# Edge attributes turned by VectorE (DVE) instead of TensorE, four buffers per stage, attribute loads from SyncE

### What does this kernel compute?

```python
Q, K, V = x @ Wq + bq, x @ Wk + bk, x @ Wv + bv          # 12500 x 96, 8 heads of 12
E = edge_attr @ We + be                                  # 412500 x 96
score = exp(clip((K[src] * Q[dst] / sqrt(12) * E).sum(-1), -5, 5))   # per edge and head
wV = segment_sum(V[src] * score, dst);  Z = segment_sum(score, dst)
out = layernorm(x + wV / (Z + 1e-6))
```

### What does the change do?

The four TensorE transposes of a chunk and ScalarE's copy of their result are replaced by one DVE transpose, which turns each 32 x 32 block by itself. For that the attributes are loaded in blocks: three DMAs for four chunks, each of pieces of 32 floats (128 B), where the rows were loaded in pieces of 1,536 B. Edges now lie on partitions in another order, so the source indices are loaded once at the start, turned by TensorE, and kept as a table from which ScalarE copies the indices of four chunks at a time. The tiles of each stage have four buffers; the attributes have a ring of 16 chunks and are loaded eight chunks ahead. TensorE projects a chunk in its own step; ScalarE and DVE prepare selections and turned attributes four steps ahead. Destinations are loaded by ScalarE's queue, attributes by SyncE's.

```diff
+DEPTH = 4
+SQ = 32
+EA_RING = 16
+EA_GROUP = 4
...
+        def load_edges(engine, s, g):
...
+            parts = [(s * CHUNK, g * EA_GROUP, whole)] + ([(E - CHUNK, g * EA_GROUP + whole, 1)] if whole < count else [])
+            for edge, slot, chunks in parts:
+                for k in range(0, D, SQ):
+                    engine.dma_start(ea[k:k + SQ, slot:slot + chunks, :].rearrange("i c (b f) -> i (c b) f", f=SQ),
+                                     edge_attr[bass.ds(edge, chunks * CHUNK), k:k + SQ].rearrange(
+                                         "(b i) f -> i b f", i=SQ)).then_inc(ea_in[g], 16)
...
-                sp.wait_ge(pe_step, s - HALF + PROJ_LAG)
+            def half_round(s, h, g, bases):
+
+                sp.wait_ge(pe_step, s - HALF)
                 sp.sem_inc(loads_allowed, 1)
-                load_edges(s, h)
-                load_destinations(s, h)
...
+                if not isinstance(s, int) or s + EA_AHEAD < C:
+                    sp.wait_ge(ea_turned, s + EA_AHEAD - EA_RING + EA_GROUP)
+                    load_edges(sp, s + EA_AHEAD, g)
+            sp.wait_ge(src_turned, NJ)
+            load_edges(sp, 0, 0)
+            sp.wait_ge(dst16_stored, 32)
+            load_edges(sp, EA_GROUP, 1)
             for h in range(2):
-                load_destinations(h * HALF, h)
+                load_destinations(sp, h * HALF, h)
 
             def store_queries(b, u):
...
+            pool.wait_ge(src_in, 32)
+            nc.gpsimd.tensor_copy(src_nat, src_nat.bitcast(I32)).then_inc(src_float, 1)
...
+                    for g in range(G):
+                        last = nc.tensor.transpose(bank[6 + j % 2][:, g * NQ:(g + 1) * NQ],
+                                                   src_nat[:, j * CHUNK + g * P:j * CHUNK + (g + 1) * P], ident[0:NQ, 0:NQ])
+                    last.then_inc(src_turned, 1)
...
+                    pe.wait_ge(ea_turned, s + 1)
+                    for g in range(G):
+                        nc.tensor.matmul(e_ps[v][:, g * D:(g + 1) * D], eaT[:, v, g * P:(g + 1) * P],
                                          w_e[:, :], start=True, stop=True)
...
-                    nc.scalar.copy(eaT[0:D, u % 2, :], eaT_ps[u % 2][0:D, :]).then_inc(eaT_copied, 1)
...
+                    if w % HALF == HALF - 1 and (not isinstance(t, int) or t + HALF + 1 < C):
+                        load_destinations(act, t + HALF + 1, w // HALF)
...
+                if not isinstance(s, int) or t < C:
+                    w = (u + DEPTH) % EA_RING
+                    if w % EA_GROUP == 0:
+                        landed_edges(dve, t, w)
+                    nc.vector.transpose(eaT[0:D, v, :], ea[:, w, :]).then_inc(ea_turned, 1)
```

More of the change, by code:

```diff
@@ L39, in at_least, with run_steps @@
         engine.wait_ge(sem, value)
-def run_steps(engine, step, chunks, lag, round_values=None, from_round=0, unroll=RING, ahead=0):
+def run_steps(engine, step, chunks, lag, round_values=None, lead=0, unroll=RING, ahead=0):
     rounds = (chunks - 1 - ahead) // unroll
-    if from_round == 0:
-        for s in range(unroll):
-            step(s, s, None)
+    for s in range(-lead, unroll):
+        step(s, s % unroll, None)
     with engine.Fori(1, rounds) as i:
@@ L89, in gnn_kernel @@
     EPS_LN = 1e-5
-    assert NQ * NJ == FULL and FULL == C - 1 and NP * TILES == N and DUP % G == 0
+    assert NQ * NJ == FULL and FULL == C - 1 and NP * TILES == N
     BATCHES = TILES // BATCH
@@ L93, in gnn_kernel @@
     assert N_PAD < 1 << 15 and SEL <= P
-    assert CHUNK <= 512 and BATCH * max(DZ, NP) <= 512 and NQ * G <= 512 and BATCH % 2 == 0
+    assert G * D + WIN <= 512 and D % SQ == 0 and P % SQ == 0 and BATCH * max(DZ, NP) <= 512 and NQ * G <= 512 and BATCH % 2 == 0
     kv_dram = nc.dram_tensor("kv_table", (N, 2 * D), F32)
@@ L118, in gnn_kernel @@
         w_e = sb("w_e", [DA, D])
-        x_in = sb("x_in", [P, 4, BATCH, D])
-        kv_out = sb("kv_out", [P, 4, BATCH, 2 * D])
+        kv_mem = sb("kv_mem", [P, RING * G * 2 * D])
+        kv = kv_mem[:, :].rearrange("p (c g d) -> p c g d", g=G, d=2 * D)
+        x_in = kv_mem[:, 0:4 * BATCH * D].rearrange("p (u j d) -> p u j d", j=BATCH, d=D)
+        kv_out = kv_mem[:, 4 * BATCH * D:12 * BATCH * D].rearrange("p (u j d) -> p u j d", j=BATCH, d=2 * D)
+        ea_mem = sb("ea_mem", [P, EA_RING * CHUNK])
+        ea = ea_mem[0:D, :].rearrange("p (c e) -> p c e", e=CHUNK)
+        src_nat = ea_mem[0:NQ, 0:NJ * CHUNK]
+        dst16 = ea_mem[0:NQ, NJ * CHUNK:NJ * CHUNK * 3 // 2].bitcast(I16)
+        q_out = ea_mem[:, NJ * CHUNK * 3 // 2:NJ * CHUNK * 3 // 2 + 2 * BATCH * PARTS * D].bitcast(BF16).rearrange(
+            "p (u j k d) -> p u j k d", j=BATCH, k=PARTS, d=D)
         q_rest = sb("q_rest", [P, 2, BATCH, D])
-        q_out = sb("q_out", [P, 4, BATCH, PARTS, D], BF16)
         pad_rows = sb("pad_rows", [N_PAD - N, PARTS * D], BF16)
@@ L173, in gnn_kernel @@
         bank = [ctx.enter_context(nc.psum_tensor(f"bank{i}", [P, 512], F32)) for i in range(8)]
-        eaT_ps, e_ps, q_ps, sum_ps = bank[0:2], bank[2:4], bank[4:6], bank[6:8]
+        e_ps = [bank[i][:, 0:G * D] for i in range(DEPTH)]
+        sum_ps = [bank[i][0:DZ, G * D:G * D + WIN] for i in range(DEPTH)]
+        q_ps = bank[DEPTH:2 * DEPTH]
         iota_made = sem("iota_made")
@@ L183, in gnn_kernel @@
         dst_in = sem("dst_in")
+        src_in = sem("src_in")
+        src_end_in = sem("src_end_in")
+        src_float = sem("src_float")
+        src_turned = sem("src_turned")
+        src_made = sem("src_made")
         ends_in = sem("ends_in")
@@ L213, in gnn_kernel @@
         acc_zeroed = sem("acc_zeroed")
-        ea_in = [sem(f"ea_in{i}") for i in range(2)]
+        ea_in = [sem(f"ea_in{i}") for i in range(EA_RING // EA_GROUP)]
         dst_b_in = [sem(f"dst_b_in{i}") for i in range(2)]
         q_win_in = [sem(f"q_win_in{i}") for i in range(RING)]
-        src_idx_in = [sem(f"src_idx_in{i}") for i in range(IDX_RING // IDX_GROUP)]
+        src_copied = sem("src_copied")
         loads_allowed = sem("loads_allowed")
@@ L360, in _ @@
                 load_x(sp, b, b)
-            for s in range(0, IDX_AHEAD, IDX_GROUP):
-                load_sources(sp, s, s)
             sp.wait_ge(pad_zeroed, 1)
@@ L415, in _ @@
                 load_queries(u, first_bases[u])
-            rounds = (C - 1) // RING
-            with sp.Fori(1, rounds) as i:
[L418 to L422, removed]
+            for g in range(2, EA_RING // EA_GROUP):
+                load_edges(sp, g * EA_GROUP, g)
+            for h in range(2):
+                half_round(RING + h * HALF, h, h, load_bases(sp, RING)[h * HALF:(h + 1) * HALF])
+            rounds = (C - 1 - EA_AHEAD - EA_GROUP) // EA_RING
+            with sp.Fori(1, rounds) as i:
+                for k in range(2):
+                    bases = load_bases(sp, i * EA_RING + k * RING)
+                    for h in range(2):
+                        g = (2 * k + h + EA_AHEAD // EA_GROUP) % (EA_RING // EA_GROUP)
+                        half_round(i * EA_RING + k * RING + h * HALF, h, g, bases[h * HALF:(h + 1) * HALF])
+            for s in range(rounds * EA_RING, C, HALF):
+                half_round(s, s // HALF % 2, (s + EA_AHEAD) % EA_RING // EA_GROUP, None)
             sp.wait_ge(most_ready, 1)
@@ L436, in further @@
                 first_edge = first_edge_of(c)
-                sp.dma_start(ea[:, 0, :, :], edge_attr[bass.ds(first_edge, CHUNK), :].rearrange(
-                    "(p g) d -> p g d", g=G)).then_inc(f_ea_in, 16)
+                for k in range(0, D, SQ):
+                    sp.dma_start(ea[k:k + SQ, 0, :].rearrange("i (b f) -> i b f", f=SQ),
+                                 edge_attr[bass.ds(first_edge, CHUNK), k:k + SQ].rearrange("(b i) f -> i b f", i=SQ)).then_inc(f_ea_in, 16)
                 sp.dma_start(dst_b[:, 0, :], dst16_dram[bass.ds(c * CHUNK, CHUNK)].rearrange(
@@ L456, in _ @@
             sp.wait_ge(acc_added, C)
-            further_pass(sp, further, gathered)
+            further_pass(sp, further)
             def output(b, u):
@@ L533, in gather @@
             def gather(c):
-                taken(pool, f_src_in, 16)
+                taken(pool, f_src_in)
                 for g in range(G):
@@ L587, in turn_destinations, with turn_sources @@
                     at_least(pe, rel_made, j - 1)
-                    rows = dst_nat[:, j * CHUNK:(j + 1) * CHUNK].rearrange("q (p g) -> q g p", g=G)
                     for g in range(G):
-                        last = nc.tensor.transpose(bank[6 + j % 2][:, g * NQ:(g + 1) * NQ], rows[:, g, :], ident[0:NQ, 0:NQ])
+                        last = nc.tensor.transpose(bank[6 + j % 2][:, g * NQ:(g + 1) * NQ],
+                                                   dst_nat[:, j * CHUNK + g * P:j * CHUNK + (g + 1) * P], ident[0:NQ, 0:NQ])
                     last.then_inc(dst_turned, 1)
+            def turn_sources():
+                pe.wait_ge(src_float, 1)
+                for j in range(NJ):
```

(96 more changed lines are left out.)

125 lines of the change are left out of this document (44 added, 81 removed).

### What did one profiled run look like?

One profiled execution on the slowest core, in us unless ns is written; L12 is line 12 of the kernel. 1 busy time (PEld: TensorE's weight loads), 2 busy tenths in 40 slices (PEclk: granted clock), 3 DMA queues, 4 the chain that ended last, 5 costly groups with the idle time before them and its releaser, 6 DMA issues.

```text
span 4258.1 us, 72613 instructions
## 1 busy us (share of the span) xinstructions
PE 3439.9 (81%) x19972; PEld 3381.6 (79%) x19973; DVE 2057.2 (48%) x6072; ACT 1676.9 (39%) x3477; POOL 3143.3 (74%) x3274
## 2 busy tenths in 40 slices
PE   7888888888888888888888888888888888888884
PEld 7888788888877877888887888888888887787783
DVE  4644444444444444444444444444444444444446
ACT  4533333333333333333333333333333333333334
POOL 4677777777777777777777777777777777777773
PEclk8555555555555555555555555555555555555555
DMA  8555555555555555555555555555555555555553
GB/s 247 156 138 149 138 138 143 145 138 138 149 139 137 142 145 138 137 146 141 137 138 149 138 137 138 149 138 137 142 145 139 137 143 143 137 138 145 141 139 95
DMA packets 497770, 607.51 MB, mean 143 GB/s; under 512 B 256054, under 2 KB 420225, under 8 KB 497631
## 3 DMA queue, kind: packets, MB, share of 16 engines
q0 software_dynamic: 155200, 318.39, 28.8%
q1 hardware_dynamic: 233215, 281.36, 22.5%
q10 hardware_dynamic: 109330, 7.48, 1.9%
HBM read 584.51 MB, written 22.46 MB: 143 GB/s over the span
## 4 chain that ended last, share of the span: by engine, by line
POOL 63%; issue 22%; DMA 8%; DVE 4%; PE 1%; POOLq 1%; ACT 1%; DVEq 0%; SPq 0%; ACTq 0%
POOL kv L527 63%; DMA kv<-kv_table,src_idx 6%; DVE kqe L906 1%; DMA q_table<-q_out 1%; DVE msg L910 1%; ACT spare L805 0%; POOLq L39 0%; DMA out_dram<-spare 0%; DVE raw_score L917 0%; POOLq L525 0%; PE bank L579 0%; DMA spare<-in_dst_dram 0%; DVEq L298 0%; DVE oh L901 0%; DVE kqe L898 0%
## 5 line engine op out<-in xcount | busy, mean ns | idle before, releaser
L527 POOL DMA_INDIRECT kv<-kv_table,src_idx x3224 | 3093.7, 960 | 1032.4 <-issue 966.0
L635 PE MATMUL bank<-ident,ea 128*96 128x128 f32 x3224 | 1354.9, 421 | 730.8 <-DVE kqe L906 723.0
L637 PE MATMUL bank<-w_e,eaT 97*128 97x96 f32 x6448 | 1864.2, 393 | 0.7 <-DVE kqe L906 0.7
L637 PEld LDWEIGHTS bank<-w_e,eaT 97*128 97x128 f32 x6448 | 1767.8, 334 | 0.8 <-issue 0.8
L898 DVE TENSOR_TENSOR kqe<-kv,bank 128x384 f32<-128x384 f32 x806 | 446.6, 554 | 2112.6 <-DMA kv<-kv_table,src_idx 1958.7
L635 PEld LDWEIGHTS bank<-ident,ea 128*96 128x96 f32 x3224 | 808.8, 251 | 767.4 <-issue 657.4
L651 PE MATMUL bank<-oh,msg 128*104 128x32 f32 x6448 | 1253.3, 358 | 5.7 <-DVE accT L925 5.7
L651 PEld LDWEIGHTS bank<-oh,msg 128*104 128x104 f32 x6448 | 1206.4, 292 | 5.9 <-DVE msg L910 5.9
L764 ACT ACTIVATE msg<-score 128x32 f32<-128x32 f32 x806 | 184.7, 229 | 2443.7 <-DVE score L929 1735.1
L772 ACT ACTIVATE away<-dst_b,minus_id 96x512 bf16<-96x512 int16 x806 | 581.0, 721 | 0.0
L775 ACT ACTIVATE ohT<-away 96x512 bf16<-96x512 bf16 x806 | 508.3, 631 | 25.5
(11 more groups left out here) (78 smaller groups left out, 480.4 us busy)
## 6 DMA issues: line engine op xcount, KB each, us to landing
ea<-in_edge_attr_dram SPq DMA_DIRECT2D x201, 768.0 KB, 5.3
dst_b<-dst_by_chunk SPq DMA_DIRECT2D x201, 384.0 KB
kv<-kv_table,src_idx POOLq DMA_INDIRECT x3224
q_win<-q_table SPq DMA_DIRECT2D x806, 19.9 KB
kv_table<-kv_out SPq DMA_DIRECT2D x25, 336.0 KB
q_table<-q_out SPq DMA_DIRECT2D x25, 252.0 KB
spare<-in_x_dram SPq DMA_DIRECT2D x25, 168.0 KB
out_dram<-spare SPq DMA_DIRECT2D x25, 168.0 KB
```

Of the source, the lines that this page charges most:

```text
L527: pool.indirect_dma_start(kv[:, slot, g, :], None, kv_dram[:, :], bass.IndirectOffsetOnAxis(ap=src_idx[:, u, g:g + 1], axis=0)).then_inc(k ...
L635: last = nc.tensor.transpose(eaT_ps[u % 2][0:D, g * P:(g + 1) * P], ea[:, u, g, :], ident[:, :])
L637: nc.tensor.matmul(e_ps[v % 2][:, g * D:(g + 1) * D], eaT[:, v % 2, g * P:(g + 1) * P], w_e[:, :], start=True, stop=True)
```

### How fast was the old version?

| what | value |
|---|---|
| time, median of 3 | 4251.28 us (4243.85 to 4252.23) |
| the profiled execution's own time | 4260.04 us |
| its span | 4258.1 us |
| busy: TensorE / DVE / ScalarE / POOL | 81% / 48% / 39% / 74% |
| granted TensorE clock, mean | 0.512 |
| DMA moved | 607.51 MB, 143 GB/s over the span |
| chain that ended last | POOL 63%, issue 22%, DMA 8%, DVE 4% |

### Faster or slower?

The kernel now needs 0.6% more time.

The changed kernel takes 4274.09 us (median of 8 executions, 4269.63 to 4277.63), the kernel before 4249.38 us in the same comparison (8 executions). The ratio is 1.006, 95% interval 1.0049 to 1.0071: slower by 0.6%, about 25 us. The profiled execution took 4283.01 us, its span is 4281.2 us, at a mean granted clock of 0.511.

A forecast was written before the change was run, and what follows sets the result against it. POOL's gathers were taken to bound the chunks, so only the start counted: 6.5 us source indices, about 6.5 us first attributes and about 4 us turning, 4251 + 17 = 4268 us, range 4236 to 4360.

The forecast's parts named there:

- POOL's gathers bound the chunks: In the chunks: 3,224 gathers of 960 ns, each with about 0.32 us idle before it, make 4126 us; TensorE and DVE wait.
- DVE's transpose fits: In the chunks: the DVE transpose, some 0.55 to 0.75 us a chunk, fits into DVE's idle time of 1958.7 us.
- 128 B pieces cost DMA time, but do not stall the gathers: In the chunks: about 16 ns a piece, DMA engines' share from 52.5% to some 68%; POOL should seldom stall.
- The source rows add 6.5 us to the start: At the start, DMA engines 89% busy at 254 GB/s: loading 1.65 MB of source indices adds 6.5 us.
- Turning them costs 4 us: At the start: turning the source indices adds about 4 us.
- The first attributes, ahead of the query stores, add 6.5 us: At the start: attribute loads of the first eight chunks, now ahead of the query stores, add about 6.5 us.
- The strongest way to the other side: At the first message: two steps less bring it earlier, POOL's 16.8 us stall shrinks, end at 4240 us; faster given 0.18.

### Why was the prediction right?

**The forecast held.** It was 4268 us in a range of 4236 to 4360, with slower as the likeliest; 4274.09 us was measured, 24.7 us above the kernel before where 17 were forecast. The chunks were rightly left out of the sum; in the sum of the start one term was missing, and the reason given for another was not borne out. The main cause is the table of source indices that the new order of edges was given: it delays the first gather (87.3 us with it, 69.1 without), and POOL, which is held up by nothing but its own issue once the first messages are through, never makes that up. With the table alone undone, and all the rest of the change kept, the kernel took 4253.4 us, 1.0001 times the kernel before.

**POOL's gathers bound the chunks.** Right. A gather took 960 ns before and 962 after; from 200 to 4100 us POOL never stood longer than 0.3 us before a gather, as before the change. So 3,224 transposes less on TensorE (1354.9 us of its busy time), and 564.7 us more on DVE, moved the chunks by 2.6 us in 4,030, no more than the same chunks scatter from kernel to kernel.

**DVE's transpose fits.** Right: 701 ns a chunk, in the estimated 0.55 to 0.75 us.

**128 B pieces cost DMA time, but do not stall the gathers.** Right, and a little too dear. The queue that carries them had 132,480 packets in 27.5% of 16 x 400 us, 13.3 ns for one, where 16 ns were forecast for a piece; the DMA engines' share went to 63%, not 68%. With these pieces in the chunks and the table undone the kernel was as fast as before (1.0001).

**The source rows add 6.5 us to the start.** Near in size, but only in part by the way forecast. The forecast divided their bytes by the 254 GB/s of the DMA engines. The rows loaded alone, and never used, in the kernel without the table put the first gather off by 7.6 us; there TensorE stood 3.67 us for node rows, and two projections behind that wait took 2.76 us each, where the same two took 1.47 and 1.52 us without the rows. The time rose by 15.8 us (4269.2 for 4253.4), of which the later first gather explains half; the other half is open. **Turning them costs 4 us.** Right: 4.4 us out of TensorE's row of node batches.

**The first attributes, ahead of the query stores, add 6.5 us.** The size was near, the reason not borne out. From the first gather to the 33rd, which is the first to need a slot again and so waits for the first message, it took 4.7 us more than before (67.1 for 62.4), and 4.4 more with the source table undone. But moving these loads behind the stores won nothing (4277.0 us, 33rd gather at 154.0 us for 154.4). By the trace SyncE spends 9.7 us to issue the six loads ahead of the stores and 12.2 us behind them, and the query windows, for which the first chunk waits, are issued after both; that this issue time is the whole of the 4.7 us was not tried by itself.

**The missing term** is the last chunk's sources and destinations, loaded in 4 B pieces. They are 4 KB, and the forecast put them at nothing. Loaded alone, and never used, in the kernel without the table they put the first gather off by 6.7 us (75.8 for 69.1), and the kernel took 4263.1 us (1.0019 times the kernel before) where it takes 4253.4 (1.0001) without them. Of the 6.7 us, 3.7 are there when TensorE starts its first projection, for which ScalarE prepares the input behind these loads. The page of the profile counts 1,056 more packets on ScalarE's queue for these 1,024 pieces, without them and with them:

```profile
q10 hardware_dynamic: 131730, 85.94, 7.4%
```

```profile
q10 hardware_dynamic: 132786, 85.95, 7.4%
```

The Trainium skill, "DMA: Bandwidth & Descriptors", section "Rules for kernel authors", says that a transfer whose last dimension is not contiguous becomes one descriptor per element; this count agrees, but for 32 packets.

**Luck in the sum.** Against the kernel before, the 33rd gather came 19.6 us later. The three forecast terms, as measured, make 7.6 + 4.4 + 4.7 = 16.7 us, close to the 17 forecast; the pieces add 6.7, and the kernel without the table has its first gather 3.4 us earlier than the kernel before, which was not forecast either: 20.0 us in all. The two that were left out pull against each other, so the forecast came nearer than its terms deserve. The sum takes the parts as independent, which no run shows.

**Where the delay sits can be moved, and is paid all the same.** The most striking row of the changed kernel, 11.10 us for the issue of one load on ScalarE's queue, is not the cause by itself. With the pieces issued by SyncE, that issue took 1.34 us, but SyncE's issue behind them took 8.69 us where it had taken 0.34, TensorE stood 4.83 us for node rows instead, and the kernel took 4274.4 us; with the source rows issued by SyncE it took 4274.8. The same page of the Trainium skill, section "Issuing engines are not separate DMA queues", says that DMAs of all engines run on the same 16 DMA engines, and that another issuing engine saves only the time to issue; both runs agree with it.

**The strongest way to the other side**, a shorter wait for the first message through two steps less, did not come: that wait of POOL was 16.8 us before and 17.25 after.

**What stays open:** a few microseconds in the chunks. The stretch from the 33rd gather to the last took 4029.5 us before, 4032.1 after, and 4022, 4023 and 4031 in three kernels that differ from each other in the start alone. With the source rows loaded alone and unused, the span was 17.1 us longer than without them, and 9.4 of these lie there; no run shows why. Each of these stretches is read from a single execution.

### What carries over to other kernels?

When one engine issues nearly without a wait from its first gather to its last, work moved between the other engines is worth nothing, as here, and what is added ahead of its first instruction is added to the end: read a change first for what it puts there. A table made once at the start can cost more than small loads spread over the run, as here, where the gathers cannot begin while it is made and the chunks have room in the DMA engines. Before a held-up issue is called the cause, take it away alone: here the time stayed, since the wait moved to the data and to the other queue. And a sum that comes out is checked term by term, for two missing terms can hide each other.

### What was not expected of the hardware?

A long hold of an issue came with the small pieces, and only beside the source rows. The edge weights' issue on ScalarE's queue took 1.22 us behind the source rows, 0.94 us behind the 4 B pieces, and 11.10 us behind both; with the rows issued by SyncE it was still held, 7.20 us. With the pieces issued by SyncE it took 1.34 us, and SyncE's store behind them 8.69 us. In the kernel without the table, where that store stands behind two loads of 16 B pieces, it took 3.80 us, and 7.54 us with the source rows loaded by ScalarE. What holds a queue there is not shown.

A wait of TensorE in the middle of its work cost twice. In the kernel without the table, with the source rows loaded all the same, it stood 3.67 us for node rows, and the granted clock, 1.00 (2.4 GHz) in the first 10 us, was 0.84 on the mean from 10 to 20 us and 0.65 from 20 to 30, part of either stretch at 1.2 GHz; the projections of a batch took 2.76 us there, and 1.56 us once the clock was back. In the kernel without the table and without the rows the clock was 1.00 throughout the first 70 us. Not all of it is in the granted clock: the first projection of a kernel, behind a wait, took 2.89 us too (before the change, after it, and without the table), where the rows give 1.00.

SyncE took 0.40 us to issue the attributes of four chunks as one load of long rows, and 3.9 to 4.7 us for the three loads of 128 B pieces, in the middle of the run (2000 to 2100 us); even that stalled no gather.
